# Attention values in two banks, with every second window crossed, and layer-1 queries and keys ahead of the projection

## What was changed

- Banks 6 and 7 become one tensor, `num_den`. The numerators of windows 0 and 1 lie in its first bank and those of 2 and 3 in its second, each beside the denominators of the other half. Before, all numerators were in bank 6, and the denominators in bank 7 and in bank 3, which the row maxima use too.
- The values of windows 1 and 3 are written by products whose output half is crossed with their input half, into the first bank of `num_den`. ScalarE copies the values in four pieces of 128 columns, before in two of 256.
- VectorE writes `max_bd` between the two reciprocals, before behind both. The layer-1 input is normalised one slot earlier, behind the first maxima.
- TensorE runs layer-1 queries and keys between the first scores and the projection, before behind the second scores.
- Waits follow: the maxima no longer wait for `rden`, and the denominators no longer for the maxima; the second numerators wait for the first reciprocal, and ScalarE's layer-1 keys for the residual's reads.

```diff
@@ -156,12 +156,14 @@
 
         st_both, s_both = (ctx.enter_context(nc.psum_tensor(n, [128, 2, 512], f32)) for n in ("st_both", "s_both"))
         bank = [st_both[:, 0, :], st_both[:, 1, :], s_both[:, 0, :], s_both[:, 1, :]]
-        bank += [ctx.enter_context(nc.psum_tensor(f"bank{i}", [128, 512], f32)) for i in range(4, 8)]
+        bank += [ctx.enter_context(nc.psum_tensor(f"bank{i}", [128, 512], f32)) for i in range(4, 6)]
+        num_den = ctx.enter_context(nc.psum_tensor("num_den", [128, 2, 512], f32))
+        bank += [num_den[:, 0, :], num_den[:, 1, :]]
         q_ps, k_ps = bank[4][:, 0:TOK], bank[5][:, TOK:2 * TOK]
-        hc_ps = [bank[i][:] for i in (0, 1, 2, 3, 7)]
-        y_ps, v_ps = bank[5][:, 0:TOK], bank[4][:, TOK:2 * TOK]
-        num_ps = bank[6][:, 0:TOK]
-        den_ps = bank[7][:, 0:2 * WTOK], bank[3][:, 0:2 * WTOK]
+        hc_ps = [bank[i] for i in (0, 1, 2, 3, 7)]
+        y_ps, v_ps = bank[5][:, 0:TOK], (bank[4][:, TOK:TOK + 2 * WTOK], num_den[:, 0, 4 * WTOK:6 * WTOK])
+        num_ps = num_den[:, :, 0:2 * WTOK]
+        den_ps = num_den[:, 1, 2 * WTOK:4 * WTOK], num_den[:, 0, 2 * WTOK:4 * WTOK]
         maxT_ps = bank[2][:, 0:WTOK]
 
 
@@ -371,10 +373,12 @@
                         act.activation(to[:, i, dst], y[:, src, rows], ACT.Identity,
                                        bias=bo_full[:]).then_inc(xn_ready[2], 1)
 
-            def q_k(l, n):
+            def q_k(l, n, d):
                 act.wait_ge(qk_done[l], n + 1)
                 wait(act, k_bd[l], 2 * n)
                 wait(act, st_done[l], 2 * n)
+                if l == 1:
+                    wait_unit(act, y_out, d, per=4)
                 for rows, source in zip(rows_of, other_rows):
                     act.activation(kT[l][rows, :], k_ps[source, :], ACT.Identity,
                                    bias=V["bk"][rows, :]).then_inc(k_sb[l], 1)
@@ -386,11 +390,12 @@
             def values(l, n):
                 act.wait_ge(v_done[l], n + 1)
                 wait(act, num_done[l], n)
-                for g, rows in enumerate(rows_of):
-                    to = vpad[l][rows, :]
-                    src = v_ps[rows, :].rearrange("p (s e d) -> p s e d", e=2, d=HD)
-                    to = bass.AP(to.tensor, to.offset + g * HD, [to.ap[0], [64, NWIN * 4], [48, 2], [1, HD]])
-                    act.activation(to, src, ACT.Copy).then_inc(v_sb[l], 1)
+                for odd_w, places in enumerate((rows_of, other_rows)):
+                    for g, rows in enumerate(rows_of):
+                        to = vpad[l][rows, odd_w * NWIN // 2 * 256:(odd_w + 1) * NWIN // 2 * 256]
+                        src = v_ps[odd_w][places[g], :].rearrange("p (s e d) -> p s e d", e=2, d=HD)
+                        to = bass.AP(to.tensor, to.offset + g * HD, [to.ap[0], [64, NWIN * 2], [48, 2], [1, HD]])
+                        act.activation(to, src, ACT.Copy).then_inc(v_sb[l], 1)
 
             def slot(d, c, b, a):
                 if live(*c):
@@ -402,7 +407,7 @@
                 if live(*c):
                     exp(*c, 1)
                 if live(*a):
-                    q_k(*a)
+                    q_k(*a, d)
             all_slots(slot)
 
 
@@ -430,7 +435,7 @@
 
             def to_base(ch):
                 act.wait_ge(base_done, ch + 1)
-                act.activation(chunk(base, ch), bank[6 + ch % 2][:], ACT.Copy).then_inc(base_sb, 1)
+                act.activation(chunk(base, ch), bank[6 + ch % 2], ACT.Copy).then_inc(base_sb, 1)
             for ch in range(CHUNKS + 2):
                 if ch < CHUNKS:
                     act.wait_ge(ig_done, ch + 1)
@@ -541,7 +546,7 @@
                     nc.vector.bn_stats(stats[:, bass.ds(n + g * PAIRS, 1), :],
                                        x2_img[:, bass.ds(n + g * PAIRS, 1), :]).then_inc(stat2_done, 1)
 
-            by_win = lambda t: t.rearrange("p (w q) -> p w q", w=NWIN)
+            by_half_unit = lambda t: t[:].rearrange("p (v q) -> p v q", v=2)
 
             def maxima(l, n, v):
                 if v == 0:
@@ -561,7 +566,7 @@
                 dve.wait_ge(num_done[l], n + 1)
                 wait_unit(dve, y_done, before(l, n))
                 dve.wait_ge(rden_done[l], 2 * n + 2)
-                nc.vector.tensor_tensor(oT[:], num_ps, rden[:], ALU.mult).then_inc(oT_done[l], 1)
+                nc.vector.tensor_tensor(by_half_unit(oT), num_ps, by_half_unit(rden), ALU.mult).then_inc(oT_done[l], 1)
 
             def max_rows(l, n, c):
                 dve.wait_ge(maxT_done[l], n + 1)
@@ -570,22 +575,23 @@
                                         ALU.mult).then_inc(max_bd_done[l], 1)
 
             def slot(d, c, b, a):
-                if live(*a) and a[0] == 1:
-                    layer1_input(a[1])
                 if live(*b):
                     maxima(*b, 0)
+                if a[0] == 2 and live(1, a[1] + 2):
+                    layer1_input(a[1] + 2)
                 if live(*d) and d[0] == 2:
                     add_residual(d[1])
                 if live(*b):
                     maxima(*b, 1)
                 if live(*c):
                     denominator(*c, 0)
-                    denominator(*c, 1)
                 if live(*b):
                     max_rows(*b, c)
                 if live(*c):
+                    denominator(*c, 1)
                     outputs(*c)
             dve.wait_ge(zeroed, 1)
+            layer1_input(0)
             all_slots(slot)
 
 
@@ -712,13 +718,12 @@
                           start=True, stop=True)
             last.then_inc(prep_pe, 1)
 
-            def maxima_banks(l, n, v, d):
+            def maxima_banks(l, n, v):
                 if v == 1:
                     wait(pe, max_done[l], 2 * n + 1)
                 else:
                     wait_unit(pe, max_done, before(l, n), per=2)
                     wait_unit(pe, max_bd_done, before(l, n))
-                    wait_unit(pe, rden_done, d, per=2)
 
             def maxima_mask(l, n, v, par):
                 w = 2 * v + par
@@ -768,13 +773,13 @@
                 if par == 1:
                     last.then_inc(st_done[l], 1)
 
-            def first_scores(c, b, d):
+            def first_scores(c, b):
 
                 if live(*c):
                     scores_wait(*c, 0)
                     score_product(*c, 0, 0)
                 if live(*b):
-                    maxima_banks(*b, 0, d)
+                    maxima_banks(*b, 0)
                     maxima_mask(*b, 0, 1)
                 if live(*c):
                     score_product(*c, 0, 1)
@@ -793,7 +798,7 @@
                         score_product(*c, 1, par)
                     if live(*b):
                         if par == 0:
-                            maxima_banks(*b, 1, d)
+                            maxima_banks(*b, 1)
                         maxima_mask(*b, 1, par)
                         maxima_product(*b, 1, par)
                 if live(*c):
@@ -819,33 +824,40 @@
                                           M["wo"][:, g * 64:(g + 1) * 64], oT_par[:, t, i], start=True, stop=True)
                 last.then_inc(y_done[l], 1)
 
-            def weighted_values(l, n, v):
-                wait(pe, v_sb[l], n * 2 + 2)
-                wait_unit(pe, oT_done, before(l, n))
+            def weighted_values(l, n, v, b=None):
+                if v == 0:
+                    wait_unit(pe, v_sb, b, per=4)
+                    wait(pe, v_sb[l], n * 4 + 4)
+                    wait_unit(pe, oT_done, before(l, n))
+                else:
+                    wait(pe, rden_done[l], n * 2 + 1)
                 vp = vpad[l].rearrange("p (w r e c) -> p w r e c", w=NWIN, r=HEADS // 2, e=2)
                 for w in range(2 * v, 2 * v + 2):
                     for e in range(2):
                         for r in range(HEADS // 2):
-                            last = mm(num_ps[32 * r:32 * r + 32, w * WTOK:(w + 1) * WTOK], vp[:, w, r, e, :],
+                            last = mm(num_ps[32 * r:32 * r + 32, v, w % 2 * WTOK:(w % 2 + 1) * WTOK], vp[:, w % 2 * 2 + v, r, e, :],
                                       P_v[:, v, r // 2, w % 2, r % 2, e * WTOK:(e + 1) * WTOK],
                                       start=e == 0, stop=e == 1)
                 if v == 1:
                     last.then_inc(num_done[l], 1)
 
-            def denominators(l, n, v, b):
+            def denominators(l, n, v):
                 wait(pe, exp_done[l], 2 * n + v + 1)
                 wait_unit(pe, rden_done, before(l, n), per=2)
-                if v == 1:
-                    wait_unit(pe, max_done, b, per=2)
                 for e in range(2):
                     for r in range(4):
                         last = mm(den_ps[v][32 * r:32 * r + 32, :], den_cols[:, e, :],
                                   P_head[:, r // 2, 2 * (r % 2) + e, v], start=e == 0, stop=e == 1)
                 last.then_inc(den_done[l], 1)
 
-            def queries_keys(l, n, b, d):
-                wait_unit(pe, v_sb, b, per=2)
```

(37 more changed lines are left out.)

## The program it belongs to

```python
def attention(x, mask):                     # x: (windows, 64 tokens, 64 channels)
    q, k, v = split(x @ w_qkv + b_qkv)      # 8 heads of 8
    p = softmax(q @ k.T / sqrt(8) + mask)
    return (p @ v) @ w_o + b_o

y = roll(window_reverse(attention(windows(group_norm(x)), 0)), -4, -4)
x = x + roll(window_reverse(attention(windows(y), shift_mask)), 4, 4)
x = x + scan_block(group_norm(x))
```

## The kernel as it stood

| what | value |
|---|---|
| median of three runs | 384.4 us (381.14 to 385.41) |
| the profiled execution's own time | 382.15 us |
| its span | 379.9 us |
| mean granted TensorE clock | 0.947 |
| busy: TensorE (PE) | 332.7 us, 88% |
| busy: VectorE (DVE) | 269.4 us, 71% |
| busy: ScalarE (ACT) | 217.3 us, 57% |
| busy: GpSimd (POOL) | 145.7 us, 38% |

### Profiler output for the unedited kernel

How to read it: one execution, slowest core, us unless ns; L and a number is a source line. 1 busy time by engine, 2 the same in 40 slices (tenths; PEclk the granted TensorE clock), 3 DMA queues, 4 the chain that set the end, 5 groups by cost and what they waited for, 6 DMA issues and landing times.

```text
span 379.9 us, 15993 instructions
## 1 busy us (share of the span) xinstructions
PE 332.7 (88%) x7068; PEld 216.7 (57%) x7068; DVE 269.4 (71%) x452; ACT 217.3 (57%) x415; POOL 145.7 (38%) x119
## 2 busy tenths in 40 slices
PE   4946999899999999999999899998778896949992
PEld 3723456666666666677667567665423554415672
DVE  1953568788688788788779688766285989952463
ACT  1363567757757867767677667653348997002221
POOL 2023474555465464564664654614000000030561
PEclk9968999999999999999999999999789998877998
DMA  8300000000000000000000000000000000000213
GB/s 233 149 1 2 2 4 3 3 3 3 6 4 3 6 3 3 3 4 5 3 4 3 3 5 4 3 3 4 2 0 0 1 2 0 0 0 0 57 57 109
DMA packets 9218, 6.71 MB, mean 18 GB/s; under 512 B 576, under 2 KB 8896, under 8 KB 9152
## 3 DMA queue, kind: packets, MB, share of 16 engines
q1 hardware_dynamic: 6976, 4.66, 4.1%
q10 hardware_dynamic: 2176, 1.05, 1.0%
HBM read 3.61 MB, written 2.10 MB: 15 GB/s over the span
## 4 chain that ended last, share of the span: by engine, by line
PE 65%; DVE 12%; ACT 11%; issue 6%; POOL 2%; DMA 2%; ACTq 1%; SPq 0%; DVEq 0%; POOLq 0%
PE st_both L753 14%; PE bank L829 7%; PE bank L852 5%; PE bank L842 5%; PE bank L862 4%; PE st_both L766 4%; PE s_both L842 4%; PE bank L811 2%; PE s_both L704 2%; DVE arena L645 2%; DVE lam_r L647 2%; PE bank L818 2%; DVE neg_max L550 2%; PE st_both L962 2%; ACT lam_b L441 2%
## 5 line engine op out<-in xcount | busy, mean ns | idle before, releaser
L300 POOL TENSOR_TENSOR arena<-kT,mat 128x512 bf16<-128x512 f32 x64 | 65.3, 1041 | 113.9 <-ACT kT L379 113.9
L550 DVE TENSOR_REDUCE neg_max<-s_both 128x16 bf16<-128x1024 f32 x64 | 78.3, 1224 | 40.3 <-PE s_both L737 40.1
L360 ACT ACTIVATE arena<-st_both 128x1024 f32<-128x1024 f32 x64 | 65.6, 1024 | 69.9 <-PE st_both L766 68.6
L753 PE MATMUL st_both<-arena,kT 32*64 32x256 f32 x1024 | 78.9, 403 | 4.3 <-ACT arena L360 3.2
L304 POOL TENSOR_TENSOR arena<-qT,mat 128x1024 f32<-128x1024 f32 x32 | 61.1, 1911 | 0.0
L325 POOL TENSOR_TENSOR inp_r<-arena,lam_r 128x512 f32<-128x512 f32 x6 | 12.1, 2022 | 89.5 <-DVE lam_r L647 76.0
L557 DVE RECIPROCAL rden<-bank 128x128 f32<-128x128 f32 x32 | 30.6, 957 | 21.7 <-PE bank L842 20.4
L829 PE MATMUL bank<-arena 128*32 128x64 f32 x2048 | 41.8, 221 | 3.1 <-issue 3.1
L753 PEld LDWEIGHTS st_both<-arena,kT 32*64 32x64 f32 x1024 | 30.7, 133 | 18.1 <-issue 7.6
L829 PEld LDWEIGHTS bank<-arena 128*32 128x32 f32 x2048 | 34.7, 110 | 4.9 <-issue 3.6
L379 ACT ACTIVATE kT<-bank,vec 64x256 f32<-64x256 f32 x64 | 30.1, 470 | 4.7 <-PE bank L853 3.0
(11 more groups left out here) (140 smaller groups left out, 577.4 us busy)
## 6 DMA issues: line engine op xcount, KB each, us to landing
gate<-x SPq DMA_DIRECT2D x8, 256.0 KB, 4.6
out<-o_sb SPq DMA_DIRECT2D x16, 64.0 KB
out<-o_sb ACTq DMA_DIRECT2D x16, 64.0 KB
mat<-mats SPq DMA_DIRECT2D x1, 676.0 KB, 5.7
inp_b<-bmats SPq DMA_DIRECT2D x1, 672.0 KB, 6.4
mat<-mats SPq DMA_DIRECT2D x1, 128.0 KB, 2.2
vec<-vecs SPq DMA_DIRECT2D x1, 5.0 KB, 5.3
```

Source lines behind the costliest of these rows:

```text
L300: nc.gpsimd.tensor_tensor(kbd_v[l][:, :, half], by_head(kT[l])[:, :, half], head_only[:, :, half], ALU.mult).then_inc(k_bd[l], 1)
L360: act.activation(P_row[:, v], st_both[:], ACT.Exp).then_inc(exp_done[l], 1)
L550: nc.vector.tensor_reduce(neg_max[:, :, v * 2 * QH:(v + 1) * 2 * QH], s_both[:].rearrange("p s (c k) -> p s c k", k=WTOK), AX.X, ALU.max, ...
L753: mm(st_win[rows_of[i // 2], i % 2, par], kT[l][quad[i], at_w], qbd_v[l][quad[i], :, at_w], start=par == 0, stop=False)
```

## Measured

New time over old: 1.0072, so slower.

The changed kernel takes 384.88 us (median of 20 runs) beside 383.94 us for the kernel before (20 runs); 376.5 us was forecast. The measured ratio, 1.0072 with a 95% interval of 1.0043 to 1.0101, compares fast runs alone, that is runs within 1.5% of the fastest of their kernel. By this ratio the change is slower by about 2.8 us, by the medians of all runs by 0.9 us.

What follows compares the result with a forecast made beforehand. The prediction took TensorE, held up by its helpers in each attention slot, as the bound. Layer-2 slot -0.5 + 0.35 us and the other about -0.35 made -0.5 us a pair, times sixteen -8 us: 376.5 us, range 369.5 to 383.

Steps and rivals of the forecast that it cites:

- The cost of the copies: ScalarE, layer-2 slot: four value copies of 0.28 us, 1.1 us in place of 0.76, on the path to the queries.
- the gain of the earlier max_bd: First scores, both slots of a pair: most of TensorE's 0.52 us idle goes, bounded by masked keys to some 0.45 us.
- VectorE's sequence stays as long: Attention stage: with max_bd ahead of the second reciprocal, VectorE's sequence keeps its length, so the outputs come no later.
- Moving the layer-1 queries only fills time: TensorE, attention stage: the moved layer-1 queries only fill time in which the projection waits for the outputs; no size given.
- The crossed products: TensorE's sixteen value products: about 0.68 us in two quadrants, estimated 0.42 us in four.
- The rival that the forecast named: Copies each cost a whole one: layer-2 slot loses 0.75 us, shared-bank waits eat layer-1 gain; 390 us; slower: chance 0.12.

## Looking back

### Why the prediction was wrong

The main cause of the outcome is the split of the value copies. Two ScalarE copies of 378 ns became four of 271 ns, in each of 32 units. A slot is one step of the attention's pipeline; in every second one TensorE computes the queries of layer 2. The program starts these query products when the last copy has ended: 2.54 us behind the slot's first exponential before, 2.91 us after. Splitting the copies alone, in the kernel before, cost 1.92% (388.52 us); putting the values back into one bank with two copies, in the changed kernel, took it from 0.72% slower to 0.33% faster than before. Only two of the four copies read the bank that these queries write, and they end 0.59 us ahead of the others; whether the queries could start behind these two was not tested.

The forecast was a loss of 0.35 us and a gain of 0.5 us in the slots with layer-2 queries, and a gain of about 0.35 us in the others. Measured were 0.17 us lost in the first kind (7.00 to 7.17 us) and nothing gained in the second (6.85 to 6.84 us). Point by point:

- **The cost of the copies was sized rightly.** The forecast put +0.35 us into the slot with layer-2 queries, from the two known sizes; +0.37 us was measured.
- **The step that failed is the gain of the earlier max_bd.** max_bd is the tile of row maxima that VectorE hands to TensorE ahead of the scores. The forecast took 0.5 us out of the first scores of every slot, for a pause of 0.52 us that ends when max_bd is written. The pause did go, but only 0.20 us came back in each slot: from the first reciprocal to the next exponential it is 2.94 us in place of 3.14 us, and 2.95 us in a kernel with nothing but the new order and banks. The misreading is the pause itself. It is one of TensorE's weight loads, and the matmuls whose weights were already loaded ran on through most of it: it put the next group of matmuls off by about 0.27 us (0.48 us behind the group ahead in place of 0.21 us). Without it the first scores reach their exponential in 1.35 us in place of 1.67 us, which is 0.32 us. Of these a new wait takes 0.12 us: the second numerators now share a bank with the first denominators, so they wait for the first reciprocal, and the first scores queue up behind them. With order and banks alone the kernel took 0.9933 of before, about 2.6 us less; the forecast counted on 13.6 us ahead of the copies' cost (0.5 and 0.35 us in each of 16 pairs, a part of it from faster products).
- **"VectorE's sequence stays as long" was wrong too, by 0.30 us.** max_bd had filled the time between the second reciprocal and the outputs that need it; without it they stand back to back, and from the first reciprocal to the end of the outputs it takes 2.75 us in place of 2.45 us. That this cost time was not shown: a slot's first exponential does not wait for the outputs.
- **"Moving the layer-1 queries only fills time" was wrong in the steady slots.** They stand ahead of the projection, the value products and the second scores, and VectorE's second maxima then wait 0.36 us for TensorE, so that the first reciprocal comes 3.90 us behind the exponential, and 3.67 us with the queries put back. That ate the 0.20 us of the slot. The whole time hardly moved when the queries were put back (1.0054 of before, against 1.0072). In the one profile of that kernel the first interval of the stage was 2 us longer, which would offset more than half of what the steady pairs gained. So the queries' place is not shown to be a cause of the loss, and what it is worth in all is open.
- **The crossed products did what was said.** Sixteen of them take about 0.46 us in place of 0.68 us. But in the slot with layer-2 queries TensorE was waiting for ScalarE anyway. In the other slot the saving is there (with the values put back it lengthens from 6.84 to 7.06 us), and the moved queries take it up (6.62 us with them put back). The Trainium skill's page "TensorEngine Tiling (Array Packing)", section "PSUM Bottleneck", says that packing the array speeds up TensorE and not the emptying of PSUM; this trace agrees, with 0.22 us saved on the products and 0.38 us added to the copies (from 0.78 to 1.16 us).
- **The rival that the forecast named was near.** It had the kernel slower if each of the four copies cost as much as a whole one and the new waits of the shared bank took the rest. The copies cost what was estimated, not that much, and the shared bank's wait took 0.12 us of a slot; it was above all the gain set against them that was too large. Its 390 us does not follow from its terms either: 0.75 us against a gain of 0.5 us, in 16 pairs, makes 388.4 us.

### What to carry to other kernels

Before a product is packed better, look at who empties its bank: here the output was cut into pieces at other partitions and needed four copies in place of two, and on ScalarE half the columns still cost 72% of the time (271 of 378 ns). An independent instruction between a producer and its consumer on one engine may be hiding the wait between them, and moving it forward can expose that wait, as max_bd did here. Before a stall is counted as a gain, look whether the matmuls stood still or only the weight loads ahead of them, and for the next wait in the same slot: here 0.52 us without weight loads put the matmuls off by 0.27 us, and taking them away was worth 0.20 us.

### What the runs showed of the hardware that was not expected

VectorE's normalisation of the layer-1 input takes 0.40 us when GpSimd is idle. Beside it, the same instruction took up to 0.90 us in the kernel after, and up to 1.70 us in the kernel before. Timeline of the kernel after, one of either kind, with GpSimd's product beside the second and VectorE's next reciprocal behind it:

```profile
32.36 0.40 DVE L532 TENSOR_SCALAR xn<-arena,rstd,shift 128x256 f32<-128x256 f32 x1
```

```profile
113.61 1.89 POOL L306 TENSOR_TENSOR arena<-qT,mat 128x1024 f32<-128x1024 f32 x1
...
114.75 0.90 DVE L532 TENSOR_SCALAR xn<-arena,rstd,shift 128x256 f32<-128x256 f32 x1
...
117.70 0.96 DVE L562 RECIPROCAL rden<-num_den 128x128 f32<-128x128 f32 x1 [0.72 <-PE num_den L849]
```

GpSimd's product ends at 115.50 us and VectorE's instruction at 115.65 us; another pair in the same trace ends at 58.19 and 58.34 us. Wherever GpSimd ran on for at least 0.25 us, VectorE's instruction ended about 0.15 us after GpSimd's, however early it began. The Trainium skill's page "SBUF — State Buffer", section "Who interferes with whom", says that a VectorE instruction that reads through both port pairs (it counts tensor_scalar among those that can) shares one with GpSimd as an exclusive lock, and that the second to issue blocks until the first is through. The trace agrees in that the end is tied to GpSimd's; but only 0.15 us follows it, where the whole instruction takes 0.40 us, so not all of it was held up. Here it cost nothing that shows: behind the second maxima, which follow at 115.75 us, VectorE idles 0.72 us until the denominators are there.
